# Half of the key weights through another DMA queue, and GpSimd held back in the first feed-forward block

### Which function is being tuned?

```python
xn = _layernorm(x, axis=-1)
x = x + _L0_attn_ref(xn, Wq, bq, Wk, bk, Wv, bv) + _L0_ffn_ref(xn, W1, b1, W2, b2)

def _L0_attn_ref(X, Wq, bq, Wk, bk, Wv, bv):
    Q = X @ Wq + bq
    K = X @ Wk + bk
    V = X @ Wv + bv
    S_ = jnp.einsum('bqd,bkd->bqk', Q, K)
    S_ = jnp.tril(S_) / dk                  # dk is sqrt(1024)
    A = jax.nn.softmax(S_, axis=2)
    return jnp.einsum('bqk,bql->bql', A, V)  # V times the row sum of A

def _L0_ffn_ref(x, W1, b1, W2, b2):          # _ternary: weights of -1, 0, 1
    h = jnp.einsum('bsd,fd->bsf', x, _ternary(W1)) + b1
    h = jax.nn.gelu(h, approximate=False)
    return jnp.einsum('bsf,df->bsd', h, _ternary(W2)) + b2
```

### Which lines change?

At the start the second halves of the key weights (8 transfers of 256 KB) move from ScalarE's queue to SyncE's, behind the query weights and ahead of x; the second four row tiles of x move ahead of two small loads. GpSimd's loads for the mean of the feed-forward weights wait for the first four tiles of x too. In the first block GpSimd starts its bias additions after VectorE's sums of the Gelu output rather than after the weight sums, and leaves out tiles 0 and 1; VectorE adds both biases to these two at the end of the block's first half, and their store waits for that.

```diff
+        for o in range(8):
+            sp.dma_start(wkf[o // 4][:, (o % 4) * 1024 + 512:(o % 4) * 1024 + 1024],
+                         wkt_h.ap()[o * 128:(o + 1) * 128, 512:1024]).then_inc(d_wk[8 + o], 16)
         load_x(0)
+        load_x(1)
         sp.dma_start(nm, nmi_h.ap()).then_inc(d_ini[0], 16)
         sp.dma_start(zc, zi_h.ap()).then_inc(d_ini[1], 16)
-        load_x(1)
...
             sp.wait_ge(v_o, 12 * (k // 2) + 11 + k % 2)
+            if k == 0:
+
+                sp.wait_ge(v_b0, 1)
...
         gp.wait_ge(v_wk, 16)
+        gp.wait_ge(d_x[3], 16)
...
-        gp.wait_ge(v_w2, 5)
-        for k in range(NT):
+        gp.wait_ge(v_hx, 8)
+        for k in range(2, NT):
...
         def bias(k):
-            v.wait_ge(p_add, k + 1)
-            own.mark(v.scalar_tensor_tensor(xtile(k), bvb, rcol(k), xtile(k), ALU.mult, ALU.add))
+            if k >= 2:
+                v.wait_ge(p_add, k - 1)
+            else:
+
+                own.mark(v.tensor_tensor(xtile(k), xtile(k), b2b, ALU.add))
+                own.settle()
+            ins = v.scalar_tensor_tensor(xtile(k), bvb, rcol(k), xtile(k), ALU.mult, ALU.add)
+            if k == 1:
+                ins.then_inc(v_b0, 1)
+            else:
+                own.mark(ins)
...
             v.wait_ge(pe_v, k + 1)
+            if k < 2:
+                v.wait_ge(d_xo[k], 16)
...
-                if i == 0 and u in (8, 10):
-                    bias(u // 2 - 4)
...
-                for k in (k0 + 2, k1 + 2):
-                    if k < NT:
+                if P == 0:
+                    v.wait_ge(v_o, 12)
+                for k in (k0, k1, k0 + 2, k1 + 2):
+                    if k < NT and (P == 0 or k > k1):
                         bias(k)
...
-        for h in range(2):
-            for o in range(8):
-                a.dma_start(wkf[o // 4][:, (o % 4) * 1024 + h * 512:(o % 4) * 1024 + (h + 1) * 512],
-                            wkt_h.ap()[o * 128:(o + 1) * 128, h * 512:(h + 1) * 512]).then_inc(d_wk[8 * h + o], 16)
+        for o in range(8):
+            a.dma_start(wkf[o // 4][:, (o % 4) * 1024:(o % 4) * 1024 + 512], wkt_h.ap()[o * 128:(o + 1) * 128, 0:512]
+                        ).then_inc(d_wk[o], 16)
```

More of the change, by code:

```diff
@@ L203, in build_program @@
     v_o = sem("v_o")
+    v_b0 = sem("v_b0")
     v_hx = sem("v_hx")
```

### Where does the old version spend its time?

One profiled execution on the slowest core, in us unless ns is written; L12 is line 12 of the kernel. 1 busy time (PEld: TensorE's weight loads), 2 busy tenths in 40 slices (PEclk: granted clock), 3 DMA queues, 4 the chain that ended last, 5 costly groups with the idle time before them and its releaser, 6 DMA issues.

```text
span 2685.2 us, 35043 instructions; the slowest of 8 cores (2680.6 to 2685.4 us)
## 1 busy us (share of the span) xinstructions
PE 2620.2 (98%) x12608; PEld 1222.5 (46%) x12828; DVE 1226.2 (46%) x2053; ACT 795.4 (30%) x1468; POOL 231.8 (9%) x202
## 2 busy tenths in 40 slices
PE   6999999999997999999999999999999999999999
PEld 2444444544443444444444444444444444444444
DVE  4655876678688332424233242423324242332423
ACT  3676675554442122130312213031221303122130
POOL 0011120000002101000010100001010000101000
PEclk9999999999998999999999999999999999999999
DMA  9466763244230202011120201112020111202000
GB/s 283 136 207 199 234 197 115 96 157 149 87 95 1 79 3 77 32 48 40 40 79 4 75 32 47 40 40 79 6 74 32 47 41 39 79 8 72 32 24 32
DMA packets 55799, 211.68 MB, mean 79 GB/s; under 512 B 6176, under 2 KB 6704, under 8 KB 52048
## 3 DMA queue, kind: packets, MB, share of 16 engines
q1 hardware_dynamic: 33696, 135.94, 15.0%
q0 software_dynamic: 19632, 69.30, 8.5%
q10 hardware_dynamic: 2304, 4.20, 0.5%
HBM read 163.27 MB, written 48.23 MB: 79 GB/s over the span
## 4 chain that ended last, share of the span: by engine, by line
PE 96%; DMA 1%; issue 1%; DVE 1%; ACTq 1%; ACT 0%; POOL 0%; DVEq 0%; POOLq 0%
PE ps L922 32%; PE ps L905 29%; PE ps L810 17%; PE ps L797 8%; PE ps L893 8%; DMA w2s<-wkt 1%; PE ps L777 1%; ACTq L719 1%; PE ps L845 0%; PE ps L814 0%; ACT xnt L713 0%; DVE xnt L644 0%; DVE xnt L646 0%; DVE xnt L645 0%; POOL r L441 0%
## 5 line engine op out<-in xcount | busy, mean ns | idle before, releaser
L922 PE MATMUL ps<-xnt,w1s 128*128 128x512 bf16 x4000 | 879.3, 379 | 7.7 <-ACT ps L690 1.8
L768 ACT ACTIVATE r<-ps,b1l 128x512 f16<-128x512 f32 x512 | 351.6, 687 | 1479.3 <-PE ps L922 1479.3
L922 PEld LDWEIGHTS ps<-xnt,w1s 128*128 128x128 fp8e4 x4096 | 400.7, 98 | 486.4 <-issue 3.6
L635 DVE TENSOR_TENSOR r<-r,ps 128x512 f32<-128x512 f32 x384 | 264.1, 688 | 509.2 <-PE ps L905 491.6
L810 PE MATMUL ps<-xnt,r 128*128 128x512 bf16 (+3 forms) x2252 | 466.3, 361 | 2.3
L644 DVE TENSOR_TENSOR xnt<-r 128x512 f16<-128x512 f16 x128 | 56.5, 441 | 595.7 <-ACT r L768 595.7
L810 PEld LDWEIGHTS ps<-xnt,r 128*128 128x128 bf16 x2304 | 216.8, 98 | 222.0
L441 POOL TENSOR_TENSOR r<-r 128x1024 f32<-128x1024 f32 x64 | 157.8, 2468 | 1636.5 <-DMA r<-x 1581.1
L483 DVE TENSOR_REDUCE r<-ps 128x1 f32<-128x512 f32 (+3 forms) x288 | 183.8, 644 | 167.8 <-PE ps L810 163.4
L905 PE MATMUL ps<-w2s,xnt 128*128 128x512 fp8e4 x1024 | 234.2, 382 | 13.3 <-DVE r L648 13.3
L690 ACT ACTIVATE ps<-ps,r 128x512 f32<-128x512 f32 (+3 forms) x288 | 180.1, 625 | 183.4 <-DVE r L483 181.8
(11 more groups left out here) (85 smaller groups left out, 1327.1 us busy)
## 6 DMA issues: line engine op xcount, KB each, us to landing
r<-x SPq DMA_DIRECT2D x125, 512.0 KB, 4.6
out<-r SPq DMA_DIRECT2D x64, 512.0 KB, 3.7
w2s<-w1t POOLq DMA_DIRECT2D x32, 512.0 KB, 7.2
w2s<-w2t POOLq DMA_DIRECT2D x32, 512.0 KB, 5.7
r<-w1t POOLq DMA_DIRECT2D x32, 512.0 KB, 5.7
r<-w2t POOLq DMA_DIRECT2D x32, 512.0 KB, 3.8
xs<-xnt SPq DMA_DIRECT2D x14, 1024.0 KB, 5.7
xnt<-xs SPq DMA_DIRECT2D x14, 1024.0 KB, 7.3
```

The lines of the kernel that those rows point to most:

```text
L635: v.tensor_tensor(xh, xh, bank(m % 4), ALU.subtract if minus else ALU.add).then_inc(v_o, 1)
L768: a.activation(ht[:, f * 512:(f + 1) * 512], bank(4 + f % 2), AF.Gelu, bias=b1l[:, f:f + 1]).then_inc(a_h, 1)
L922: k = t.matmul(bank(4 + f % 2), w1s[:, j * FF + f * 128:j * FF + (f + 1) * 128], xnt[:, slot + j * 512:slot + (j + 1) * 512], start=j == 0 ...
```

### How fast was the old version?

| | us |
|---|---|
| median of 3 runs (two of them 2687.53 and 2690.41) | 2690.41 |
| the profiled execution | 2687.71 |
| its span on the slowest core | 2685.4 |
| TensorE busy | 2620.2 (98%) |
| TensorE's first matmul begins, after a wait for ScalarE's cast of wq | 25.46 |
| TensorE's longest later wait: product 1 of the first block, for VectorE's last sum of the Gelu output | 13.3 |
| VectorE's sums in that block, first start to last end | 833.74 to 860.45 |
| one such sum while undisturbed, and the step to the next | 0.42, and 0.33 to 0.34 |
| GpSimd's first five additions of b2 | 834.04 to 853.28 |

### What was predicted before the run?

TensorE, busy 98% of the span, was taken to bound the kernel; 10 us from the start and 15 from the first feed-forward block, together 25 from about 2688, gave 2663 us, range 2655 to 2677.

### What happened to the run time?

The kernel now needs 0.87% less time.

| | before | after |
|---|---|---|
| median of four runs, us | 2689.4 | 2665.88 |
| median without the slowest of the four, us | 2688.39 | 2664.97 |
| ratio, with 95% interval | | 0.9913 [0.9891, 0.9936] |
| the profiled execution | 2687.71 | 2664.97 |
| its span on the slowest core | 2685.4 | 2663.2 |

The ratio leaves out the slowest run of each four (2993.34 and 2736.57 us), which the chip ran in a slower state; by the others the kernel is 0.9% faster, about 23 us. Every trace is that of the slowest core of its run (core 6 before, core 5 after), if no other is named.

The account below looks back on a forecast made before the run.

Parts of the forecast that it names:

- the loads at the start: Start of the kernel: ScalarE casts as query weights land, so TensorE begins sooner; counted at 10 us.
- the first feed-forward block: VectorE's sums, held up by GpSimd's additions, run undisturbed and remove nearly all of TensorE's 13.3 us wait; counted at 15 us.
- undisturbed sums: First feed-forward block: forty sums of 0.335 us from 833.74 end at 847.2, just when TensorE finishes product 0.
- The bias work moved back: Behind the block's first half it costs VectorE some 5 us more there, but stays hidden.
- slack of about 10 us: Attention of tile 2 must be done only before 901, about 10 us after it ended.
- all weights there at 30 us: Start: with x behind them, all 8.4 MB of query and key weights are there at about 30 us.
- the first 64 matmuls: Start: they should end near 30 us instead of 41.
- the matrix: Start: its ready time moves from 59.4 us to 47 to 50.
- The low clock: Start: a low clock while TensorE runs in short bursts could halve the 10 us.
- the first four row tiles of x: Start: x lands by about 37 us and its statistics fit before the matrix is ready.

Follow-up runs that it names:

- run 44: Not a run number: 44 counts packets; that run held the key weights' second halves until the last query tile landed, against the kernel after: 2668.41 us.

### Why was the prediction right, and which term was too large?

The forecast was 2663 us, 25 us less: 10 from the loads at the start, 15 from the first feed-forward block. Measured were 2665 us and 23 us less; by the traces of the slowest cores 7.0 from the start and 15.8 from the block.

**The main cause: VectorE's sums ahead of product 1.** The forecast said that two bias operations and GpSimd's additions held VectorE's sums back, and that undisturbed sums would end just as TensorE finishes product 0. They do: TensorE's wait fell from 13.3 us to 0.05, and the 32 matmuls behind it from 9.63 to 7.07 us. In the trace before, the 13.3 us add up from VectorE's timeline:

```profile
842.84 3.28 DVE L620 SCALAR_TENSOR_TENSOR r<-r,rr 128x1024 f32<-128x1024 f32 x1 [2.31 <-POOL r L441]
846.04 2.56 DVE L644 TENSOR_TENSOR xnt<-r 128x512 f16<-128x512 f16 x1
848.53 2.55 DVE L645 TENSOR_TENSOR xnt<-r 128x512 f16<-128x512 f16 x1
851.00 2.56 DVE L646 TENSOR_TENSOR xnt<-r 128x512 f16<-128x512 f16 x1
853.48 0.41 DVE L647 TENSOR_TENSOR r<-r 128x512 f16<-128x512 f16 x1
853.82 0.41 DVE L648 TENSOR_TENSOR r<-r 128x512 f16<-128x512 f16 x1
854.15 1.27 DVE L620 SCALAR_TENSOR_TENSOR r<-r,rr 128x1024 f32<-128x1024 f32 x1
```

2.3 us are the wait for GpSimd's first addition, 2.5 the two bias operations at their usual 1.28, 2.0 what the first of them took longer, and 3 x 2.14 what three sums took longer: 13.2. With the loads put back and only this block changed, the kernel took 0.9937 of the time before, 17 us less (15 by the medians), so the block stands on its own.

**Silence of GpSimd was not needed.** The forecast gave the two halves of the edit one price; the runs part them. With GpSimd adding beside the sums, but the biases of tiles 0 and 1 left behind the block's first half, the time was 2663.84, the same as with GpSimd silent (2664.97). With GpSimd silent and the biases between the sums, TensorE waited 5.1 us and its next matmuls were slower by 1.6: 2671.57 us. With both put back, except that VectorE did not wait for GpSimd, TensorE waited 11.3 us: 2679.26 us. The times are of one run each; the waits are the same on all eight cores. So the sums have to run without a break; GpSimd hurts only where something between them lets it in. The Trainium skill (SBUF — State Buffer, section "Who interferes with whom") says that a vector operation with two inputs in SBUF contends with a GpSimd operation that reads SBUF, and that "Issue order, not op shape, decides who blocks." The traces agree that the two block each other: an addition took 15.42 us beside unbroken sums instead of 2.35, and a sum 2.56 us instead of 0.41 once GpSimd had its turn. By issue order alone the addition, which the trace has beginning at 826.34, 0.31 us after the first of the 40 sums, would have had its turn behind that one; it ended only 2.2 us after the fortieth, and there the measurement decides.

**The bias work moved back stayed hidden,** as forecast: VectorE's attention work on tile 2 (values times row factor) ended at 875.5, and TensorE went on at 878.6 without idle time. Of the forecast's slack of about 10 us 3 were left.

**The term that was too large: the start.** The forecast had all weights there at 30 us. By bytes that was nearly right (256 GB/s for 20 us and 318 for 10 make 8.3 of 8.4 MB), though VectorE began to cast the last of the key weights' second halves only at 36.85, which held nothing up. It then let the first 64 matmuls end near 30 too and the matrix be ready at 47 to 50. Four of the eight cores did as forecast: cores 1, 2, 4 and 6 cast the last query tile by 25.6, ended the 64 matmuls at 28.6 to 29.0 and had the matrix at 47.1 to 49.8. The other four did not, and the slowest core sets the time. There the last query tile was cast at 30.38, though its load was issued ahead of the second halves, and behind it came a cast of 1.06 us and the last eight matmuls: the 64 ended at 33.6. TensorE then waited 1.0 us for VectorE to empty two banks, and the 80 matmuls took 17.4 us: the matrix was ready at 52.0. So what the forecast left out is that one mean rate does not tell when the last tile lands on the slowest core. The low clock, for which it allowed, was no part of it: the matmuls took 0.43 us each only until 16.8 us, and TensorE waited for tiles afterwards. Nor were the first four row tiles of x, which landed only by 43.5 where the forecast had about 37: their normalization still ended at 49.3, ahead of 52.0.

Why the last tile is late on some cores stays open. With the second halves held until all query tiles had landed, the latest core still cast its last one at 28.58, against 29.65 to 30.38 in four runs with the loads as changed; so by one run some 1 to 2 us of the latest core's go to the second halves. The rest is a tail: on a late core of that run 44 packets moved between 25 and 28 us, with 9% of the 16 engines' time in use. That share is that of one or two engines (0.09 x 16 = 1.4); that they lag is an estimate from it and not shown. In the kernel after, one core of each pair 0 and 1, 2 and 3, 4 and 5, 6 and 7 was early and the other late; whether neighbours hold each other up was not tested.

### What carries over to other kernels?

Price a chain of pipelined stages by its last piece: a stage that consumes tiles as they land ends one cast and one group of matmuls after the last tile, however early the others came, and where every core counts, after the last tile of the slowest core. Work put between the operations of a tight stretch costs its own length and may let another engine in; move it behind the stretch first, and ask only then whether the other engine has to be held back. A wait of TensorE costs more than its length where the clock falls in it or right behind it, here 1.6 us on 5.1 and 2.6 on 13.3.

### What did the runs show of the hardware?

- Between VectorE's sums, with no pause between them, an addition of GpSimd made no headway: it took 15.42 us instead of the 2.35 it takes alone, and ended 2.2 us after the last sum. Once GpSimd had its turn, the two went on in turns, one addition and one operation of VectorE (2.56 us for a sum of 0.41), until the additions were done.
- The first loads of both weights, on two queues, ended late in a few packets: on the slowest core of the run that held the second halves until the last query tile, 44 packets of 6.3 MB were left after 25 us and took until 28, though the core had moved 266 GB/s from 20 to 25 and no later load was issued yet. On cores 1, 3, 5 and 6 of that run the last query tile was cast by 25.7 us. The Trainium skill (DMA: Bandwidth & Descriptors, section "Why a DMA increments its semaphore by 16 and not by 1") says that a transfer's engines finish independently and that its semaphore counts them all; the trace agrees as far as the last query tile was cast only after those packets, at 28.34.
- TensorE's granted clock fell in its long waits or at their end: it was 0.50 (1.2 GHz) from 855 to 860.5 us in the wait of 13.3 us, with 1.00 ahead of the wait; in the run with the biases between the sums and GpSimd silent, whose wait of 5.1 us ended at 845.6, it was 1.00 from 840 to 845 and 0.66 on the mean from 845 to 850.
- Equal loads do not land equally on all cores: in the kernel after, the cast of the last query tile began between 25.02 us (core 2) and 30.38 us (core 5) of the core's span.
